# Cross attention on eight cores: another order of the first loads, and two first casts shared by two engines

## The edit

Context 1 goes into a transfer of its own ahead of the first value weights, and x moves from context 1's transfer into that of context 3. In the plan the keys of context 1 (`K 0 1`, `K 1 1`) come ahead of the first value unit, and x and the value weights' casts move with their transfers. The hi pieces of context 1 and of value weights 0 are made by two engines: ScalarE casts chunk 0, VectorE chunk 1, with two new semaphores that the products wait on.

```diff
--- before.py
+++ after.py
@@ -12,9 +12,10 @@
 TRANSFERS = [
     [("wk", 0), ("c", 0)],
     [("wk", 1)],
+    [("c", 1)],
     [("wv", 0)],
-    [("c", 1), ("x",)],
-    [("c", 2), ("c", 3)],
+    [("c", 2)],
+    [("c", 3), ("x",)],
     [("wv", 1)],
     [("wq", 0)],
     [("wk", 2)],
@@ -139,6 +140,8 @@
         rstd_done = sem("rstd_done")
         xn_done = sem("xn_done")
         c_hi = sem("c_hi")
+        c1_hi = sem("c1_hi")
+        wv0_hi = sem("wv0_hi")
         c_lo = sem("c_lo")
         wk_hi = [sem(f"wk_hi{i}") for i in range(len(WK_GROUPS))]
         wk_lo = [sem(f"wk_lo{i}") for i in range(len(WK_GROUPS))]
@@ -197,8 +200,8 @@
-        plan = [("wk", 0), ("c", 0), ("wk", 1), ("wv", 0), ("K", 0, 0), ("c", 1), ("K", 1, 0), ("x",), ("c", 2), *V(0, 0),
-                ("K", 0, 1), ("K", 1, 1), ("c", 3), *V(0, 2), ("wv", 1), ("K", 0, 2), ("K", 1, 2), ("X",), *W(0, 4, 5),
+        plan = [("wk", 0), ("c", 0), ("wk", 1), ("c", 1), ("K", 0, 0), ("wv", 0), ("K", 1, 0), ("c", 2), ("K", 0, 1), ("K", 1, 1),
+                *V(0, 0), ("c", 3), ("x",), *V(0, 2), ("wv", 1), ("K", 0, 2), ("K", 1, 2), ("X",), *W(0, 4, 5),
                 ("wk", 2), ("Q", 0), *W(0, 6, 7), ("wv", 2), ("wv", 3),
                 *scores(0), *K(2), *V(1, 0, 2),
                 *T(0), *scores(1), *W(2, 0, 1, 2), ("PV", 0),
@@ -343,8 +346,10 @@
                         nc.scalar.copy(c_hl[:, 0, 0, 0], c_raw(0)[:, 0]).then_inc(c_hi, 1)
                         nc.scalar.copy(c_hl[:, 0, 0, 1], c_raw(0)[:, 1]).then_inc(c_hi, 1)
                     else:
+                        chunks = slice(0, 1 if i[0] == 1 else DC)
                         act.wait_ge(*landed("c", *i))
-                        nc.scalar.copy(c_hl[:, 0, i[0]], c_raw(i[0])).then_inc(c_hi, 1)
+                        nc.scalar.copy(c_hl[:, 0, i[0], chunks], c_raw(i[0])[:, chunks]).then_inc(c_hi, 1)
                 elif what == "x":
                     act.wait_ge(*landed("x"))
                     nc.scalar.activation(square[:], xres, ACT.Square, accum_out=ssq[:]).then_inc(sq_done, 1)
@@ -353,8 +358,10 @@
                     act.wait_ge(*landed("wk", *i))
                     nc.scalar.copy(wk_hl[:, 0, a:b], wk_raw(i[0])).then_inc(wk_hi[i[0]], 1)
                 elif what == "wv":
+                    chunks = slice(0, 1 if i[0] == 0 else DC)
                     act.wait_ge(*landed("wv", *i))
-                    nc.scalar.copy(wv_hl[:, 0, i[0]], wv_raw(i[0])).then_inc(wv_hi, 1)
+                    nc.scalar.copy(wv_hl[:, 0, i[0], chunks], wv_raw(i[0])[:, chunks]).then_inc(wv_hi, 1)
                 elif what == "wo":
                     a, b = WO_GROUPS[i[0]]
                     act.wait_ge(*landed("wo"))
@@ -434,6 +441,10 @@
                         dve.wait_ge(c_hi, 2)
                         lo(c_hl[:, 1, 0, 1], c_raw(0)[:, 1], c_hl[:, 0, 0, 1]).then_inc(c_lo, 1)
                     else:
+                        if i[0] == 1:
+                            dve.wait_ge(*landed("c", 1))
+                            nc.vector.tensor_copy(c_hl[:, 0, 1, 1], c_raw(1)[:, 1]).then_inc(c1_hi, 1)
+                            dve.wait_ge(c1_hi, 1)
                         dve.wait_ge(c_hi, i[0] + 2)
                         lo(c_hl[:, 1, i[0]], c_raw(i[0]), c_hl[:, 0, i[0]]).then_inc(c_lo, 1)
                 elif what == "wk" and i[0] <= 1:
@@ -450,6 +461,9 @@
                     dve.wait_ge(rstd_done, 1)
                     nc.vector.tensor_scalar(xn[:], xres, rstd[:, 0:1], None, ALU.mult).then_inc(xn_done, 1)
                 elif what == "wv" and i[0] == 0:
+                    dve.wait_ge(*landed("wv", 0))
+                    nc.vector.tensor_copy(wv_hl[:, 0, 0, 1], wv_raw(0)[:, 1]).then_inc(wv0_hi, 1)
+                    dve.wait_ge(wv0_hi, 1)
                     dve.wait_ge(wv_hi, 1)
                     lo(wv_hl[:, 1, 0], wv_raw(0), wv_hl[:, 0, 0]).then_inc(wv_lo[0], 1)
                 elif what == "X":
@@ -551,7 +565,7 @@
                         else:
                             piece = 3 if h == 2 else h
-                            need |= {(0, 0, 0): [(c_hi, piece + 2)], (0, 1, 0): [(c_lo, piece + 2)]}
+                            need |= {(0, 0, 0): [(c_hi, piece + 2)], (0, 0, 1): [(c1_hi, 1)], (0, 1, 0): [(c_lo, piece + 2)]}
                     else:
                         need = {(0, 0): [(wk_lo[group_of(WK_GROUPS, t)], 1)]}
                     cols = key_columns(t, h)
@@ -565,8 +579,10 @@
                         group, k = divmod(first + m, KW // P)
                         need = {}
                         if g == 0:
-                            need = {(0, 0): [(c_hi, group + 2), (wv_hi, 1)], (1, 0): [(c_lo, group + 2)],
-                                    (0, 1): [(wv_lo[0], 1)]}
+                            need = {(0, 0): [(c_hi, group + 2), (wv_hi, 1)], (0, 0, 1): [(wv0_hi, 1), (c1_hi, 1)],
+                                    (1, 0): [(c_lo, group + 2)], (0, 1): [(wv_lo[0], 1)]}
+                            if group == 0:
+                                need[0, 0, 1] = [(wv0_hi, 1)]
                         elif first == 0:
                             need = {(0, 0): [(wv_lo[g], 1)]}
                         last = split_product(bank(n)[:, VW * m:VW * m + VW], lambda l, c: c_hl[:, l, group, c, P * k:P * k + P],
```

## The computation

```python
# x (2,512,256), ctx_1024 (2,1024,256), 16 heads of 64, float32
var = mean(square(x), axis=-1, keepdims=True)
normed = x * rsqrt(var + 1e-6) * norm_w
q = split_heads(normed @ wq)        # wq, wk, wv: (256, 1024)
k = split_heads(ctx_1024 @ wk)
v = split_heads(ctx_1024 @ wv)
attn = softmax(einsum('bhqd,bhkd->bhqk', q, k), axis=-1)
ctx = merge_heads(einsum('bhqk,bhkd->bhqd', attn, v))
return x + ctx @ wo                 # wo: (1024, 256)
```

## The kernel as it stood

| what | before |
|---|---|
| time, median of 3 | 103.04 us (102.81 to 104.22) |
| profiled execution, its time | 103.19 us |
| its span, slowest core (core 0) | 101.4 us |
| spans of the other cores | 99.9 to 101.1 us |
| busy: PE, ScalarE, VectorE, GpSimd | 94%, 61%, 55%, 16% of the span |
| chain that ended last | PE 87%, DMA 7%, SyncE 1%, ScalarE 1% |
| mean granted TensorE clock, core 0; median of cores 4 to 7 | 0.984; 0.999 |

### One profiled run, no edit

How to read it: one execution, slowest core, us unless ns; L and a number is a source line. 1 busy time by engine, 2 the same in 40 slices (tenths; PEclk the granted TensorE clock), 3 DMA queues, 4 the chain that set the end, 5 groups by cost and what they waited for, 6 DMA issues and landing times.

```text
span 101.4 us, 2266 instructions; the slowest of 8 cores (99.9 to 101.4 us)
## 1 busy us (share of the span) xinstructions
PE 95.3 (94%) x934; PEld 81.9 (81%) x934; DVE 55.3 (55%) x91; ACT 61.8 (61%) x119; POOL 16.2 (16%) x28
## 2 busy tenths in 40 slices
PE   4986999999999999999999999999999999999980
PEld 4975988887798788879978897999798889988860
DVE  0542747020785393089619927990697199368811
ACT  5433972536596686659586955914596866457510
POOL 2000231060800000200620091002004600200000
PEclk9999998889999999999999999999999999999998
DMA  2999999900000000000000000000000000000001
GB/s 67 202 243 268 325 333 313 347 29 0 0 0 0 6 0 0 0 10 0 3 0 0 6 0 0 0 0 6 0 0 0 6 0 0 0 6 0 0 0 52
DMA packets 2025, 5.64 MB, mean 56 GB/s; under 512 B 224, under 2 KB 480, under 8 KB 1888
## 3 DMA queue, kind: packets, MB, share of 16 engines
q1 hardware_dynamic: 2016, 5.51, 17.9%
HBM read 5.37 MB, written 0.13 MB: 54 GB/s over the span
## 4 chain that ended last, share of the span: by engine, by line
PE 87%; DMA 7%; SPq 1%; ACT 1%; issue 1%; DVE 0%
PE ps L503 43%; PE ps L628 15%; PE ps L598 12%; PE ps L611 9%; DMA raw<-stream 7%; PE ps L541 4%; PE ps L517 4%; SPq L267 1%; ACT c_hl L347 1%; DVE osb L489 0%; ACT ctx_hl L396 0%; PE ps L533 0%
## 5 line engine op out<-in xcount | busy, mean ns | idle before, releaser
L469 DVE TENSOR_REDUCE minus_max<-ps 128x1 f32<-128x1024 f32 x16 | 18.8, 1220 | 24.3 <-PE ps L598 24.3
L503 PE MATMUL ps<-wv_hl,c_hl 128*128 128x256 f32 (+1 forms) x144 | 25.2, 327 | 0.5 <-ACT wv_hl L357 0.5
L503 PE MATMUL ps<-c_hl,wk_hl 128*128 128x512 f32 (+1 forms) x108 | 24.5, 375 | 1.0 <-ACT c_hl L347 1.0
L503 PEld LDWEIGHTS ps<-wv_hl,c_hl 128*128 128x128 f32 x144 | 21.5, 193 | 3.3 <-issue 1.0
L331 ACT ACTIVATE probs<-ps,minus_max 128x1024 f32<-128x1024 f32 x16 | 17.9, 1118 | 9.1 <-DVE minus_max L469 9.1
L503 PEld LDWEIGHTS ps<-c_hl,wk_hl 128*128 128x128 f32 x108 | 18.3, 188 | 6.4 <-issue 3.3
L336 ACT COPY probs_T<-ps 128x512 f32<-128x512 f32 x29 | 15.0, 601 | 2.9 <-PE ps L611 2.9
L628 PE MATMUL ps<-probs_T,v 128*64 128x128 f32 x256 | 16.0, 276 | 0.0
L628 PEld LDWEIGHTS ps<-probs_T,v 128*64 128x64 f32 x256 | 14.0, 137 | 1.5 <-issue 0.7
L598 PE MATMUL ps<-k_hl,q_hl 64*128 64x512 f32 x96 | 13.3, 405 | 0.0
L421 DVE TENSOR_SCALAR probs<-probs,rec 128x1024 f32<-128x1024 f32 x16 | 12.1, 753 | 0.6
(11 more groups left out here) (43 smaller groups left out, 59.1 us busy)
## 6 DMA issues: line engine op xcount, KB each, us to landing
raw<-stream SPq DMA_DIRECT2D x3, 512.0 KB, 9.9
raw<-stream SPq DMA_DIRECT2D x3, 384.0 KB, 10.1
raw<-stream SPq DMA_DIRECT2D x4, 256.0 KB, 9.1
raw<-stream SPq DMA_DIRECT2D x1, 1024.0 KB, 13.0
raw<-stream SPq DMA_DIRECT2D x1, 385.0 KB, 7.1
raw<-stream SPq DMA_DIRECT2D x1, 128.0 KB, 3.3
out<-osb SPq DMA_DIRECT2D x1, 128.0 KB, 1.7
```

The costliest lines, as they stand in the source:

```text
L469: nc.vector.tensor_reduce(minus_max[:, h:h + 1], S[h % 2].rearrange("p b k -> p (b k)"), AX.X, ALU.max, negate=True).then_inc(max_done, 1)
L503: last = mm(dst, lhs(l, c), rhs(r, c), start=(m == 0), stop=(m == len(terms) - 1))
```

## Measured

The edit saved 0.95% of the run time.

| | before | after |
|---|---|---|
| time, median of 16 runs each | 103.22 us (102.72 to 114.22) | 102.28 us (101.90 to 102.76) |
| ratio of after to before | | 0.9905, interval 0.9877 to 0.9932 |
| profiled execution, its time | 103.19 us | 102.19 us |
| span of its slowest core | 101.4 us (core 0) | 100.4 us (core 7) |
| busy: PE, ScalarE, VectorE | 94%, 61%, 55% | 95%, 61%, 57% |

The kernel is 0.94 us faster, 0.95% by the ratio: within 2%, and clear of the noise. Runs more than 1.5% above the fastest of their kernel, or with a whole die behind, are left out of the ratios, which takes out some of the runs described next and leaves others in. In 20 of 57 runs of the kernel before that were taken beside the experiments, and in none of the 16 after, one core's mean granted clock was 0.977 to 0.983; the median of those 20 runs is 104.2 us, that of the other 37 is 103.09.

A forecast was written before the change was run, and what follows sets the result against it. PE was taken to bound the kernel from the first key product on; idle of some 0.4 in place of 1.5 us would bring about 1.0 us to the end: 102.0 us, range 101.2 to 102.9.

The forecast's parts named there:

- what bounds the kernel: From the first key product on, PE runs nearly without a break, 87% of the last-ending chain; idle removed there shortens the span equally.
- the landing of value weights 0: In the new transfer order, value weights 0 land at about 8.2 us, ready at 8.6 with a half cast; idle 0.1 to 0.2.
- the step that made context 3 a mere condition: Before the next long key product at about 12.0 us: context 3 lands at about 10.64, is ready at about 12.05, just holding.
- the idle time ahead of two products on core 0: PE waits 0.50 us before the first value product and 1.00 before context 1's keys; some 0.4 remains in place of 1.5.
- strongest way to no gain: Value weights 0 land only at 9.1 us and context 3 with x comes late behind ScalarE's queue, leaving 103.2 us; no separate chance.
- the half casts: Casts on ScalarE of half of context 1 and of value weights 0: context 1's half ready after 0.41 us rather than 0.62.
- the landing of context 1: Taking value weights 0's place in the stream, context 1 lands at about 6.3 us, half ready at about 6.7; idle 0.15 to 0.2.

## Review

### Why the prediction was right in its time and partly wrong in its reasons

**The main cause.** Most of the 0.94 us comes from two edits of the transfer list that bring most of it only together: x no longer shares the transfer of the third piece of 256 KB that PE needs (context 1, before), and contexts 2 and 3 come in transfers of their own, so that ScalarE casts context 2 while context 3 is on its way. With these two alone the kernel took 102.42 us (ratio 0.9913), against 102.28 (0.9905) for the whole change. With x moved and the contexts in one transfer it took 103.07 us (0.999); with the contexts cut and x left in front its ratio was 1.0002. The mean span over all cores of all runs, 100.77 us before, fell by 0.13 us with x moved, by 0.32 with the contexts cut and by 0.75 with both. Before the change two chains reached the first key product of 512 columns, the long one, at nearly the same moment (within 0.1 us on one core), one through context 1, one through the casts of contexts 2 and 3; shortening one leaves the other. Two things were not separated: where x was moved and the contexts were left in one transfer, x rode with them, and wherever x moved, ScalarE's squares of it moved too.

**Right: what bounds the kernel.** Once the long key product runs, PE works without a wait that matters, and what is saved ahead of it is kept. On a core whose clock was full in both traces up to there, the way from that product to the first transposes took 17.96 us before and 17.97 after; the product came 0.97 us earlier, and the core's span was 0.8 us shorter (101.1 and 100.3).

**Right on the average, by luck on core 0: the landing of value weights 0.** The prediction let them land at 8.2 us, 1.9 us after context 1 in place of 2.85, because 129 KB fewer stand in front. Their casts began between 7.99 and 8.64 us on the eight cores; that of context 1 with x, in the same place of the stream before, between 7.76 and 9.70. But the distance to context 1 was between 0.89 and 3.15 us, 1.77 in the mean. On core 0 two errors cancelled: context 1 came 1.0 us later than predicted, and value weights 0 only 0.98 us behind it.

**Wrong: the step that made context 3 a mere condition.** The prediction counted the idle time ahead of two products on core 0, 1.5 us, as what there is to win. It put context 3 at 12.05 us, a sum whose terms it did not give, against a product at 12.0, and said that this "just holds"; a late context 3, behind ScalarE's queue, stood in its strongest way to no gain, as a risk of the change. But it was a second chain of the same length before the change already, and on three other cores PE waited for it then, 0.26 to 0.33 us. It held because context 2 had been given a transfer of its own, which stood in no term of the sum: in the mean of the cores the cast of context 2 began at 9.67 us after, at 10.34 before, and at 10.66 with both contexts and x in one transfer. In that last kernel PE waited 0.83 us for context 3 on core 0. After the change the cast of context 3 began at 11.75 us there and took 0.62, so it was ready later than predicted, but the product started only at 12.52.

**Wrong in size: the half casts.** The halves took 0.41 us on ScalarE, as foreseen, and 0.29 on VectorE, in place of 0.62 for a whole cast, and each was counted into the sum at its full 0.2 us. With them as the only change the kernel took 103.26 us (ratio 1.0007), since the wait moved to context 3. On top of the new transfers and order they are worth some 0.27 us of the mean span (100.12 us with whole casts and 99.85 with the change, not taken side by side), which the ratios do not settle.

**Wrong in size: the landing of context 1.** It was put at 6.3 us from one core of one execution. Its cast began between 5.42 and 7.66 us after; on core 0 at 7.32, and the idle time in front of its first product was 0.67 us, not 0.15 to 0.2. So the long product started at 12.52 us there, not 12.0, and came forward by 0.51 us, not 1.0. That the time came out close to 102.0 us is in part luck. It rests on the other cores and runs, whose mean span fell from 100.77 to 99.85 us, and in part on the clock (the last paragraph of this section).

**The order itself.** Keys of context 1 ahead of the first values, the part that the change is named for, gained nothing in time: with order and transfers, but whole casts, 102.62 us, against 102.42 with the transfers alone. It may do something else. Of all runs of the three kernels with the new order, 2 of 40 had a core whose mean granted clock was about 0.98; of those of the five kernels with the old order, 33 of 106. The kernels differ in other things too, and the share among the old ones varies widely, so this is a hint and not shown.

**A share that was not forecast.** In 20 of 57 runs before, and in none of 16 after, one core's mean granted clock was about 0.98. Without such runs the medians are 103.09 and 102.28 us, so about 0.8 us of the gain does not depend on them. Two kept traces have a core at 0.977, both of other kernels, and both show one event: PE waits over 2 us for the second piece of 256 KB, value weights 0, and the granted clock then drops to 0.50 for some three microseconds. The runs of before may have the same cause, but no trace of one was kept, and why they became rare was not tried.

### What to carry to other kernels

When idle time in front of a unit is to be removed, list every chain that ends there with its own finish time, those without a visible wait too: a chain that ends 0.1 us ahead of the bounding one caps the gain. A transfer should hold only what its first reader needs; bytes for later in front of it and two pieces tied together both cost here, and undoing one of the two showed in no ratio, undoing both gave 0.9913. Take landing times and waits from all cores, not from the slowest of one run.

### What the runs showed of the hardware that was not expected

**A piece can land well after its place in the stream.** Before, context 1 with x ends 1153 KB, 1.18 MB, into the stream. On core 0 it landed at 9.15 us, though the rate row of the page (67, 202, 243 and 268 GB/s in the first slices of 2.535 us) adds up to some 1.7 MB by then: later transfers had moved meanwhile. From core to core its cast began between 7.76 and 9.70 us in one execution. The Trainium skill, "DMA: Bandwidth & Descriptors", section "Why a DMA increments its semaphore by 16 and not by 1", says that a transfer is spread over engines that finish independently and has landed only when all have; the trace agrees, with 1.7 MB moved against 1.18 needed, but which part of the transfer came late is not shown.

**A long wait of PE at the start costs twice.** In the kernel with contexts 2 and 3 in transfers of their own and x still in front, value weights 0 landed at 8.30 us on core 6. The timeline of its PE:

```profile
9.06 2.90 PE L504 MATMUL ps<-wv_hl,c_hl 128*128 128x256 f32 x12 [2.22 <-ACT wv_hl L358]
```

The same core in stretches (us; busy us of PE, its weight loads, VectorE, ScalarE, GpSimd; granted clock, DMA share, GB/s):

```profile
9.00:10.00 1.00, 0.94 (x4) 0.97 (x5) 0.98 (x2) 0.19 (x1) 0.00 (x0) 0.50 1.13 309
10.00:11.00 1.00, 1.00 (x7) 1.00 (x6) 0.00 (x0) 0.54 (x2) 0.00 (x0) 0.50 0.87 271
11.00:12.00 1.00, 1.00 (x7) 1.00 (x7) 0.88 (x2) 1.00 (x5) 0.15 (x1) 0.50 1.02 340
12.00:13.00 1.00, 1.00 (x9) 1.00 (x9) 0.35 (x2) 0.86 (x3) 0.60 (x2) 0.86 0.91 332
```

After 2.22 us without work the granted clock stood at 0.50, the lower of its two levels (1.2 of 2.4 GHz), for some three microseconds, and the first twelve matmuls took 2.90 us in place of 1.85. This core ended at 102.3 us, the next at 100.9. With x moved as well it happened again, on the same core, after a wait of 2.15 us:

```profile
9.05 2.90 PE L504 MATMUL ps<-wv_hl,c_hl 128*128 128x256 f32 x12 [2.15 <-ACT wv_hl L358]
```

That core ended at 102.5 us, the next at 100.6. In the kernel with the new order and whole casts a core waited 2.04 us and its granted clock stayed at 1.00. The Trainium skill, "TensorE: Matmul & The Clock Gate", section "What's actually happening", says that a gate sets the array's clock by how busy it has recently been; the trace agrees, with 0.50 behind the wait. In the profile of after no wait of PE between the first products was longer than 0.93 us.
